# A three-stage decoder layer on one core: the temperature on its own semaphore, a second queue for an x tile, and identity transposes around the first transposes

## The chip, the core and the metric

The kernel runs on one core of a Trainium2 chip. The metric is the device time of one execution in microseconds (us); a smaller one is better. The engines are TensorE (PE), VectorE (DVE), ScalarE (ACT), GpSimd (POOL) and SyncE (SP). Each takes its own instructions strictly in the order in which they are written, and they wait for each other by semaphores only. A wait at the head of an engine's instructions therefore holds everything behind it on that engine.

## The reference

2048 tokens (32 sequences of 64) of width 256 pass through three residual stages: a gated linear recurrence, an attention over a context and the sequence itself, and a mixture of 8 experts.

```python
x = x + attn(layernorm(x))     # xr, y = x W_xy; causal conv of xr; two sigmoid gates;
                               # h_t = a_t h_(t-1) + sqrt(1 - a_t^2) * gate * conv;  (gelu(y) * h) W_resid
x = x + xattn(layernorm(x))    # keys and values: ctx and x; softmax(q k / 16) v, then wo
x = x + ffn(layernorm(x))      # inh = sigmoid(x Wr / temperature); weights of 8 experts from inh;
                               # sum over e of weight_e * (silu(x Wg_e) * (x Wu_e)) Wd_e
```

The recurrence's decay rate is 8 softplus(a_param); the kernel evaluates it on small [128, 2] tiles. The temperature enters only in the third stage, as the scale of a tanh.

## The kernel before

The tokens stand as 16 tiles of 128 rows. They are worked in five blocks of 2, 4, 4, 4 and 2 tiles (`TILES`). The three stages of a block follow each other, and the blocks overlap: while one block is in the experts, the next is in its recurrence or attention. The experts are 40 steps (`STEPS`) of one expert and one block each. Every large product is a sum of three fp32r products of high and low parts (`split_product`, L1125 to L1133); ACT makes the high parts, DVE and POOL the low parts.

The order of the work on each engine is a list of calls written out by hand, one list for each engine. The ones that matter here, with their lines:

- SP issues the loads in a fixed order: the two x tiles of block 0 (L341), the two halves of `w_xy` (L343), `w1` (L345), `w_att` (L346), the context of block 0 into `ctx_in` (L338), the second half of the attention weights into `h_raw` (L348, the weights that the "fold" multiplies), the other x tiles (L349), the router's weights, further contexts and the experts (L327). A load that reuses a buffer waits at SP for the buffer, and holds the loads behind it.
- ACT issues two small loads itself, `channel_vecs` (L599) and the temperature (L600). Both add 16 to one semaphore, `s_vec`.
- DVE begins with `softplus_argument` (L1825), which waits for both small loads, then makes the statistics of the first layer norm (`ln_statistics`, L1607 to L1613), normalizes the tiles (`normalize`, L1625), and makes the low parts of the transposed tiles (`rest_of_t1`, L1631) and of `w_xy` (L1831). `decay_argument` (L1837 to L1844) starts with two steps on the temperature.
- POOL makes the identity (L397, L399), the reciprocal deviations (`inverse_deviation`, L405) and the low parts of the expert weights (`expert_lo`, L429).
- PE's first work is `t1(0)`: four transposes of the two normalized tiles (L1143), two for each half of the columns. Then come `xr(0, c)` (12 matmuls, L1130), the keys of the context (`k_context`, L1122), the gates (L1181), the fold (L1122), `y(0, c)`, values, more keys, and the projection out of the stage, `resid(0, 0)` (L1122). DVE adds that to x (`x1`, L1695), and block 1 begins.

Block 0's recurrence is a chain through four engines: transposes on PE, `take_t1` on ACT, `rest_of_t1` on DVE, `xr` on PE, `take_xr` on ACT, the convolution on DVE (four steps for each half c), the gates on PE, sigmoids, exponentials, tanh, squares, roots and gelu on ACT, the scan on DVE, `resid` on PE.

```python
            def softplus_argument():
                dve.wait_ge(s_vec, 32)
                setup(dve.scalar_tensor_tensor(out=sp[:, 0, :], in0=vec[:, :, 7], scalar=-1.0, in1=vec[:, :, 7],
                                               op0=ALU.mult, op1=ALU.max), last=True)
```

Of the kernel before, what the change touches and what calls it, by code (L numbers as in the profile page):

```python
# [5 lines left out]
ALU = mybir.AluOpType  # L6
# [5 lines left out]
P = 128  # L12
# [92 lines left out]
def decoder_kernel(nc, x, ctx_t, w_xy_d, w_att_d, w_stage1, w_router, channel_vecs, w_experts, temperature, out):  # L105
# [10 lines left out]
    with ExitStack() as stack:  # L116
# [102 lines left out]
        s_vec = sem("vec_in")  # L219
        s_out = sem("out_written")  # L220
# [68 lines left out]
        SETUP_STEPS = 8 + ATANH_TERMS + 4  # L289
# [29 lines left out]
        def _(sp_eng):  # L319
# [20 lines left out]
            for t in range(TILES[0]):  # L340
                sp_eng.dma_start(x_all[:, t, :], x_tiles[:, t, :]).then_inc(s_x0[t], 16)  # L341
# [53 lines left out]
        def _(pool):  # L395
# [47 lines left out]

            for c in range(2):
                inverse_deviation(0, c)
            earlier_experts()
            for c in range(2):
                input_gate(0, c)
            for c in range(2):
                expert_lo(0, c)  # L450
            expert_lo(0, 2)
            inverse_deviation(1, 0)
            for c in range(2):
                input_gate(1, c)
            inverse_deviation(0, 2)
            for c in range(2):
                expert_lo(1, c)
            expert_lo(1, 2)
            inverse_deviation(2, 0)
# [4 lines left out]
            expert_lo(2, 0)  # L464
            rest_of_h(0, 0)
            expert_lo(2, 1)
            inverse_deviation(1, 1)
            for c in range(2):
                input_gate(2, c)
            rest_of_h(1, 0)  # L470
            rest_of_h(2, 0)
            inverse_deviation(0, 3)
            expert_lo(2, 2)
# [17 lines left out]
            for c in range(2):  # L491
                expert_lo(5, c)
            for c in range(2):
                input_gate(3, c)
# [12 lines left out]
            expert_lo(6, 0)  # L507
            input_gate(4, 1)
            expert_lo(6, 1)
            inverse_deviation(2, 3)  # L510
            rest_of_h(8, 0)
            rest_of_h(9, 0)
            inverse_deviation(1, 4)
            for c in range(2):
                round_x3(3, c)
            rest_of_h(9, 1)
            for c in range(2):
                rest_of_x3(3, c)
            rest_of_h(10, 0)
            expert_lo(6, 2)  # L520
            rest_of_h(10, 1)
            rest_of_h(11, 0)
            for c in range(2):
                expert_lo(7, c)
            expert_lo(7, 2)
            for c in range(2):
                rest_of_h(12, c)
# [5 lines left out]
            for c in range(2):  # L533
                rest_of_h(13, c)
            for c in range(2):
# [3 lines left out]
            rest_of_h(17, 0)  # L539
            expert_lo(8, 0)  # L540
            rest_of_h(17, 1)
            rest_of_h(18, 0)
            expert_lo(8, 1)
            expert_lo(8, 2)
# [1681 lines left out]
```

## Time and profile before

| | |
|---|---|
| median of 3 runs | 433.15 us (433.03 to 433.76) |
| the profiled execution, its own time | 433.11 us |
| its span in the profile | 431.4 us |
| TensorE matmuls busy | 413.6 us (96%) |
| VectorE, ScalarE, GpSimd busy | 259.5, 239.1, 177.9 us (60%, 55%, 41%) |
| chain that ended last, by engine | PE 86%, ACT 5%, DVE 5%, issue 2%, DMA 1% |
| DMA | 21.20 MB, 49 GB/s in the mean |

The span is the time between the first and the last instruction that the profiler saw; the execution's own time is 1.7 us longer. Times in the trace are counted from the start of the span. In a row of the timeline the first number is the start, the second how long the instruction (or a run of equal ones, x2, x3) took, and the bracket says how long the engine stood idle before it and what released it. A busy PE is not PE at its peak: the ends of matmuls are modelled, and neighbours overlap in the rows, so how fast matmuls follow each other is read from the distance between starts.

### The profile page before, as it was taken

To read this page: it belongs to the slowest core of one execution; us is meant where nothing else is said; L and a number is where in the kernel's file an instruction comes from. 1 tells how busy PE (TensorE), PEld (TensorE's weight loads), DVE (VectorE), ACT (ScalarE), POOL (GpSimd) and SP (SyncE) were. 2 spreads that over 40 slices of the span, in tenths; PEclk is the share of its full clock that TensorE was granted. 3 is DMA by queue.
4 is the path that set the end of the run, shared out by engine and by line. 5 is a ranking of instruction groups with operands and counts; after the bars stand their busy time and mean duration, and the time that the engine had idled before them with its cause. 6 is when DMAs were issued, how large, how long until landed. Compare 5 with 4: busy or idle time off the path is not lost.

```text
span 431.4 us, 7120 instructions
## 1 busy us (share of the span) xinstructions
PE 413.6 (96%) x2601; PEld 354.9 (82%) x2601; DVE 259.5 (60%) x660; ACT 239.1 (55%) x400; POOL 177.9 (41%) x161
## 2 busy tenths in 40 slices
PE   2988999999999999999999999999999999999996
PEld 1856569778888788988898899898898998989996
DVE  4777788878799868876576357333324432433333
ACT  3786994799478986789536353232234334233321
POOL 1141624154814525152817431642273464254353
PEclk9999999999999999999999999999999999999999
DMA  7805013002200020011002000010020021021202
GB/s 259 280 2 170 1 47 135 16 24 74 68 33 2 0 99 1 2 35 40 2 26 73 2 0 2 3 71 0 2 71 3 2 80 45 0 74 51 96 0 74
DMA packets 11666, 21.20 MB, mean 49 GB/s; under 512 B 1264, under 2 KB 6128, under 8 KB 11632
## 3 DMA queue, kind: packets, MB, share of 16 engines
q1 hardware_dynamic: 11344, 20.75, 14.9%
q8 instruction: 21, 0.34, 0.3%
q14 instruction: 13, 0.11, 0.1%
q10 hardware_dynamic: 288, 0.01, 0.0%
HBM read 18.65 MB, written 2.10 MB: 48 GB/s over the span
## 4 chain that ended last, share of the span: by engine, by line
PE 86%; ACT 5%; DVE 5%; issue 2%; DMA 1%; POOLq 0%; DVEq 0%; POOL 0%; ACTq 0%
PE bank L1130 70%; PE bank L1122 7%; PE bank L1181 2%; PE bank L1143 2%; PE bank L1290 2%; DVE xc L1660 2%; PE bank L1272 1%; DMA temp<-temperature 1%; PE bank L1302 1%; ACT sig L647 1%; DVE xc L1657 1%; ACT a L656 1%; DVE x1t_lo L1631 0%; ACT L656 0%; ACT x3t L625 0%
## 5 line engine op out<-in xcount | busy, mean ns | idle before, releaser
L1130 PE MATMUL bank<-x3t_parts,w_hi 128*128 128x512 f32 (+1 forms) x640 | 167.3, 350 | 0.5 <-ACT keys L688 0.4
L435 POOL TENSOR_TENSOR h_lo<-h_raw,h_hi 128x512 fp32r<-128x512 f32 x64 | 82.4, 1296 | 145.2 <-ACT h_hi L765 145.2
L1130 PEld LDWEIGHTS bank<-x3t_parts,w_hi 128*128 128x128 f32 x640 | 110.2, 189 | 15.7 <-issue 2.0
L1130 PE MATMUL bank<-x3t_parts,w_lo 128*128 128x512 f32 (+1 forms) x320 | 111.1, 347 | 0.0
L1800 DVE TENSOR_TENSOR h_raw<-bank,h_raw 128x512 f32<-128x512 f32 x64 | 43.9, 689 | 96.8 <-ACT h_raw L761 79.7
L761 ACT ACTIVATE h_raw<-bank 128x512 f32<-128x512 f32 x64 | 38.2, 598 | 94.5 <-PE bank L1130 94.3
L1130 PE MATMUL bank<-w_hi,h_hi 128*128 128x256 f32 x256 | 73.7, 288 | 0.1
L1130 PE MATMUL bank<-w_hi,h_lo 128*128 128x256 f32 x256 | 72.2, 282 | 0.0
L1130 PE MATMUL bank<-w_lo,h_hi 128*128 128x256 f32 x256 | 71.8, 280 | 0.0
L1811 DVE SCALAR_TENSOR_TENSOR x_all<-bank,combine,x_all 128x256 f32<-128x256 f32 x128 | 55.1, 478 | 24.1 <-PE bank L1130 23.8
L1130 PEld LDWEIGHTS bank<-x3t_parts,w_lo 128*128 128x128 f32 x320 | 60.6, 189 | 7.8
L429 POOL TENSOR_TENSOR w_lo<-w_raw,w_hi 128x512 fp32r<-128x512 f32 x42 | 53.9, 1302 | 23.6 <-ACT w_hi L757 23.6
L765 ACT ACTIVATE h_hi<-h_raw 128x512 fp32r<-128x512 f32 x64 | 40.0, 630 | 38.2 <-DVE h_raw L1800 38.2
L1130 PEld LDWEIGHTS bank<-w_lo,h_hi 128*128 128x128 f32 x256 | 48.7, 190 | 1.3 <-issue 0.5
L1130 PEld LDWEIGHTS bank<-w_hi,h_hi 128*128 128x128 f32 x256 | 48.1, 188 | 1.7 <-issue 0.7
L1130 PEld LDWEIGHTS bank<-w_hi,h_lo 128*128 128x128 f32 x256 | 47.9, 187 | 0.0
L405 POOL TENSOR_TENSOR rstd<-var_eps,exponent 128x4 f32<-128x4 f32 (+1 forms) x15 | 14.9, 993 | 27.4 <-DVE var_eps L1613 26.6
L757 ACT ACTIVATE w_hi<-w_raw 128x1024 fp32r<-128x1024 f32 (+1 forms) x28 | 23.2, 838 | 3.0 <-DMA w_raw<-w_experts 2.2
L1660 DVE SCALAR_TENSOR_TENSOR xc<-xr_pad,vec,xc 128x512 f32<-128x512 f32 (+1 forms) x30 | 21.3, 710 | 2.8
L412 POOL TENSOR_TENSOR sig<-xc,sig 128x512 f32<-128x512 f32 (+1 forms) x10 | 11.1, 1119 | 28.0 <-ACT sig L647 28.0
L1625 DVE TENSOR_SCALAR xn<-x_all,mv,rstd 128x256 f32<-128x256 f32 x48 | 20.3, 481 | 2.9 <-POOL rstd L405 2.9
L1143 PE MATMUL bank<-ident,xn 128*128 128x128 f32 x96 | 13.6, 280 | 8.2 <-DVE xn L1625 7.4
(145 smaller groups left out, 602.1 us busy)
## 6 DMA issues: line engine op xcount, KB each, us to landing
w_raw<-w_experts SPq DMA_DIRECT2D x14, 512.0 KB, 3.5
w_raw<-w_experts SPq DMA_DIRECT2D x14, 256.0 KB, 2.8
out<-x_all SPq DMA_DIRECT2D x8, 256.0 KB, 3.3
x_all<-x SPq DMA_DIRECT2D x1, 1792.0 KB, 11.5
ctx_in<-ctx_t SPq DMA_DIRECT2D x3, 512.0 KB, 4.7
h_raw<-ctx_t SPq DMA_DIRECT2D x2, 512.0 KB, 6.1
ctx_in<-ctx_t SPq DMA_DIRECT2D x3, 256.0 KB, 3.2
w_raw<-w_xy SPq DMA_DIRECT2D x2, 256.0 KB, 4.0
```

The costliest lines, as they stand in the source:

```text
L429: pool.tensor_tensor(w_lo[:, load % 2, at], w_raw[:, at], w_hi[:, load % 2, at].bitcast(F32), ALU.subtract).then_inc(wlo_done.sem, 1)
L435: pool.tensor_tensor(hidden(h_lo, n, f), hidden(h_raw, n, f), hidden(h_hi, n, f).bitcast(F32), ALU.subtract).then_inc(hlo_done.sem, 1)
L757: act.activation(w_hi[:, load % 2, cols], w_raw[:, cols], ACT.Copy).then_inc(whi_done.sem, 1)
L761: act.activation(hidden(h_raw, n, f), hidden_bank(n, f, 0), ACT.Silu).then_inc(silu_done.sem, 1)
L765: act.activation(hidden(h_hi, n, f), hidden(h_raw, n, f), ACT.Copy).then_inc(hhi_done.sem, 1)
L1122: last = pe.matmul(dst, lhs(k), rhs(k), start=(k == 0), stop=(k == C - 1))
L1130: last = pe.matmul(dst, p(k), q(k), start=(n == 0), stop=(n == 3 * C - 1))
L1143: last = pe.transpose(dst[c][:, chunk(t)], xn[n][:, t, chunk(c)], ident[:])
L1625: dve.tensor_scalar(xn[n][:, t, :], x_all[:, START[b] + t, :], mv[:, n, t, 0:1], rstd[:, n, t:t + 1], ALU.subtract, ALU.mult).then_inc(ln_ ...
L1660: ins = dve.scalar_tensor_tensor(out=view, in0=src, scalar=vec[:, c, i:i + 1], in1=view, op0=ALU.mult, op1=ALU.add)
L1800: dve.tensor_tensor(hidden(h_raw, n, f), hidden_bank(n, f, 1), hidden(h_raw, n, f), ALU.mult)\
L1811: dve.scalar_tensor_tensor(out=x_all[:, at, :], in0=down_bank(n, half)[:, D * (t % 2):D * (t % 2) + D], scalar=combine[:, at, e:e + 1], in ...
```

## The change

- The temperature gets a semaphore of its own, `s_temp`. Its two steps on DVE leave `decay_argument` and become `half_inverse_temperature`, called after `decay_rates`; the first tanh that uses the result waits for `s_half`.
- The second x tile of block 0 is loaded from ACT's queue, between the two small loads, instead of SP's.
- `keep_busy(n)` transposes the identity n times into a PSUM bank that is free then, and nobody reads it. PE runs 20 such transposes before `t1(0)` and 6 between `t1(0)` and `xr(0, 0)`.
- The lists of calls of all five engines are written in another order, from block 0 to the last experts. The number of other instructions is the same.

```diff
-            for t in range(TILES[0]):
-                sp_eng.dma_start(x_all[:, t, :], x_tiles[:, t, :]).then_inc(s_x0[t], 16)
+            sp_eng.dma_start(x_all[:, 0, :], x_tiles[:, 0, :]).then_inc(s_x0[0], 16)
...
-            for c in range(2):
-                load_expert(0, c)
+            load_expert(0, 0)
+            load_context(2)
+            load_expert(0, 1)
             for c in range(2):
                 load_expert(1, c)
-            load_context(2)
...
             act.dma_start(vec[:], channel_vecs).then_inc(s_vec, 16)
-            act.dma_start(temp[:], temperature.partition_broadcast(P)).then_inc(s_vec, 16)
+            for t in range(1, TILES[0]):
+                act.dma_start(x_all[:, t, :], x_tiles[:, t, :]).then_inc(s_x0[t], 16)
+            act.dma_start(temp[:], temperature.partition_broadcast(P)).then_inc(s_temp, 16)
...
+            def keep_busy(count):
+
+                pe.wait_ge(s_ident, 2)
+                for n in range(count):
+                    pe.transpose(pS[1][:, 0:P], ident[:], ident[:])
...
+            keep_busy(20)
             t1(0)
+            keep_busy(6)
             for c in range(2):
                 xr(0, c)
-            k_context(0, 0)
+            for c in range(2):
+                k_context(0, c)
             gates(0, 0)
-            k_context(0, 1)
+            fold(0)
             gates(0, 1)
-            fold(0)
...
-                dve.wait_ge(s_vec, 32)
+                dve.wait_ge(s_vec, 16)
...
+            def half_inverse_temperature():
+                dve.wait_ge(s_temp, 16)
+                dve.reciprocal(half_inv_temp[:], temp[:]).then_inc(s_half, 1)
+                dve.wait_ge(s_half, 1)
+                dve.tensor_scalar(half_inv_temp[:], half_inv_temp[:], 0.5, None, ALU.mult).then_inc(s_half, 1)
...
             rest_of_w_xy(0)
             for c in range(2):
                 rest_of_t1(0, c)
+            rest_of_w_xy(1)
             decay_argument()
-            rest_of_w_xy(1)
...
             decay_series()
             decay_rates()
+            half_inverse_temperature()
```

How the order moves, at the three places of which the prediction speaks. On PE at the start (L1143, in the changed file L1148, are the transposes of `t1(0)`; L1155 the transposes of `keep_busy`; L1130 and L1135 the first of the 12 matmuls of `xr`), before:

```order
L1143 MATMUL bank6<-ident,xn1 128x128 x2
L1143 MATMUL bank7<-ident,xn1 128x128 x2
L1130 MATMUL bank6<-x1t_hi,w_xy_hi 128x256
L1130 MATMUL bank6<-x1t_lo,w_xy_hi 128x256
L1130 MATMUL bank6<-x1t_hi,w_xy_lo 128x256
```

and with the change:

```order
L1155 MATMUL bank5<-ident 128x128 x20
L1148 MATMUL bank6<-ident,xn1 128x128 x2
L1148 MATMUL bank7<-ident,xn1 128x128 x2
L1155 MATMUL bank5<-ident 128x128 x6
L1135 MATMUL bank6<-x1t_hi,w_xy_hi 128x256
```

PE has 26 transposes of the identity more: 20 before the first real transposes and 6 behind them. A little later on PE, from the keys of block 0's context (`ctx_in,w_att`) over the gates (`xc,w1`) to the fold (`w_att,h_raw`), before:

```order
L1122 MATMUL bank0<-ctx_in,w_att 128x256 x2
L1181 MATMUL bank6<-xc,w1 128x256
L1181 MATMUL bank7<-xc,w1 128x256
L1122 MATMUL bank1<-ctx_in,w_att 128x256 x2
L1181 MATMUL bank6<-xc,w1 128x256
L1181 MATMUL bank7<-xc,w1 128x256
L1122 MATMUL bank2<-w_att,h_raw 128x256 x4
```

and with the change:

```order
L1127 MATMUL bank0<-ctx_in,w_att 128x256 x2
L1127 MATMUL bank1<-ctx_in,w_att 128x256 x2
L1190 MATMUL bank6<-xc,w1 128x256
L1190 MATMUL bank7<-xc,w1 128x256
L1127 MATMUL bank2<-w_att,h_raw 128x256 x4
L1190 MATMUL bank6<-xc,w1 128x256
L1190 MATMUL bank7<-xc,w1 128x256
```

The second keys have moved ahead of the first gates, and the fold in between the two halves of the gates. On POOL, from the second half of block 0's gated input (`sig<-xc,sig`) to the low parts of the second expert (`w_lo`), before:

```order
L412 TENSOR_TENSOR sig<-xc,sig 128x256 x2
L429 TENSOR_TENSOR w_lo<-w_raw,w_hi 128x512 x3
L405 TENSOR_TENSOR rstd<-var_eps,exponent 128x2
L412 TENSOR_TENSOR sig<-xc,sig 128x512 x2
L405 TENSOR_TENSOR rstd<-var_eps,exponent 128x4
L429 TENSOR_TENSOR w_lo<-w_raw,w_hi 128x512 x3
```

and with the change:

```order
L413 TENSOR_TENSOR sig<-xc,sig 128x256 x2
L430 TENSOR_TENSOR w_lo<-w_raw,w_hi 128x512 x2
L406 TENSOR_TENSOR rstd<-var_eps,exponent 128x2
L430 TENSOR_TENSOR w_lo<-w_raw,w_hi 128x512
L413 TENSOR_TENSOR sig<-xc,sig 128x512
L430 TENSOR_TENSOR w_lo<-w_raw,w_hi 128x512
```

The reciprocal deviation of block 0's second layer norm (`rstd`, 128x2) now stands before the third piece of the first expert's low parts instead of behind it.

On ACT the parallel moves are: `take_kctx(0, 0)` between the two `take_xr(0, c)`, and `take_fold(0)` from behind the squares of block 0 to a place between its two pairs of sigmoids; the first rounding of `w_xy` ahead of `softplus_exp`; and, around block 1, both pieces of `expert_hi(0, ...)` ahead of `take_vctx(0, 0)`, both pieces of `expert_hi(1, ...)` ahead of the first sigmoid, and both `decay_of(1, c)` ahead of `exponentials(0)`.

## Rows read from the trace of the kernel before

**Rows 1.** The page's 40 equal slices: the granted clock of TensorE.

```profile
PEclk9999999999999999999999999999999999999999
```

**Rows 2.** A stretch: length; busy us of PE, PEld, DVE, ACT, POOL; clock, DMA.

```profile
40.00:423.00 383.00, 380.32 (x2442) 328.65 (x2442) 229.56 (x574) 213.57 (x353) 167.69 (x142) 1.00 0.11 35
```

**Rows 3.** The timeline of the first 10 us: identity, loads by SP, the first chain.

```profile
1.27 0.29 POOL L399 TENSOR_SCALAR_AFFINE_SELECT ident<-ident 128x128 f32<-128x128 f32 x1 [0.24 <-POOL ident L397]
...
3.63 0.62 SPq L338 DMA_DIRECT2D ctx_in<-ctx_t  x1
4.29 0.67 SPq L348 DMA_DIRECT2D h_raw<-w_attention  x1
4.78 0.16 DVE L1826 SCALAR_TENSOR_TENSOR sp<-vec 128x2 f32<-128x2 f32 x1 [4.78 <-DMA temp<-temperature]
4.86 0.74 DVE L1607 BATCH_NORM_STATS2 stats<-x_all 128x6 f32<-128x256 f32 x2
...
5.62 1.33 ACT L773 ACTIVATE w_xy_hi<-w_raw 128x512 fp32r<-128x512 f32 x2 [0.45 <-DMA w_raw<-w_xy]
...
7.42 1.13 PE L1143 MATMUL bank<-ident,xn 128*128 128x128 f32 x4 [7.42 <-DVE xn L1625]
...
8.16 0.81 ACT L605 ACTIVATE x1t_hi<-bank 128x256 fp32r<-128x256 f32 x2 [1.21 <-PE bank L1143]
```

**Rows 4.** DMA issues of the first us: KB each, median us from issue to landing.

```profile
x_all<-x SPq DMA_DIRECT2D x1, 128.0 KB, 2.3
...
x_all<-x SPq DMA_DIRECT2D x1, 128.0 KB, 3.3
temp<-temperature ACTq DMA_DIRECT2D x1, 0.5 KB, 3.5
```

**Rows 5.** The timeline of PE, 9 to 22 us: `xr`, gates, `y`, fold.

```profile
9.57 0.55 PE L1130 MATMUL bank<-x1t_hi,w_xy_hi 128*128 128x256 f32 x1 [1.02 <-DVE x1t_lo L1631]
...
12.06 0.41 PE L1130 MATMUL bank<-x1t_hi,w_xy_lo 128*128 128x256 f32 x1
...
14.01 1.10 PE L1181 MATMUL bank<-xc,w 128*128 128x256 f32 x4 [0.36 <-issue]
...
18.88 0.28 PE L1130 MATMUL bank<-x1t_lo,w_xy_hi 128*128 128x256 f32 x1
...
20.06 0.27 PE L1130 MATMUL bank<-x1t_hi,w_xy_lo 128*128 128x256 f32 x1
...
20.17 1.89 PE L1122 MATMUL bank<-w_att,h_raw 128*128 128x256 f32 x8
...
21.89 0.38 PE L1122 MATMUL bank<-w_att,ctx_in 128*128 128x256 f32 x1
```

**Rows 6.** The chain that ended last, in order: start, us, what.

```profile
16.10 0.68 PE bank L1181 x2
...
21.34 0.48 ACT qk_hi L682
...
31.48 1.30 DVE var_eps L1613
...
70.85 0.87 PE bank L1143 x8
```

**Rows 7.** DMA issues: context and fold weights of block 0, us to landing.

```profile
h_raw<-w_attention SPq DMA_DIRECT2D x1, 512.0 KB, 6.9
ctx_in<-ctx_t SPq DMA_DIRECT2D x1, 256.0 KB, 6.3
```

**Rows 8.** POOL's first `w_lo`, and all `var_eps` of DVE (ns: min/median/max).

```profile
29.03 3.73 POOL L429 TENSOR_TENSOR w_lo<-w_raw,w_hi 128x512 fp32r<-128x512 f32 x3 [5.67 <-ACT w_hi L757]
...
L1613 DVE TENSOR_SCALAR var_eps<-mv x15: 169/172/1299, 5.9 to 236.4; 128x4 f32<-128x4 f32 x9, 128x2 f32<-128x2 f32 x6
```

**Rows 9.** ACT in block 0's attention: `decay_of(1, 0)`, then `take_tp(0)`.

```profile
47.05 0.72 ACT L656 ACTIVATE a<-sig,neg_decay 128x512 f32<-128x512 f32 x1
...
49.62 0.38 ACT L725 ACTIVATE probs_t<-bank 128x256 f32<-128x256 f32 x1 [0.35 <-PE bank L1279]
```

More of the change, by code:

```diff
@@ L538, in _ @@
             rest_of_h(16, 0)
[L539 to L544, printed above, removed]
-            rest_of_h(18, 1)
+            for c in range(2):
+                rest_of_h(17, c)
+            for c in range(2):
+                rest_of_h(18, c)
+            for c in range(2):
+                expert_lo(8, c)
             for c in range(2):
@@ L554, in _ @@
                 rest_of_h(23, c)
-            for c in range(2):
-                expert_lo(9, c)
-            expert_lo(9, 2)
             rest_of_h(24, 0)
@@ L560, in _ @@
                 rest_of_h(25, c)
-            expert_lo(10, 0)
+            for c in range(2):
+                expert_lo(10, c)
             for c in range(2):
@@ L799, in _ @@
             take_fold(1)
+            for c in range(2):
+                expert_hi(0, c)
             take_vctx(0, 0)
@@ L1003, in _ @@
             silu(12, 0)
+            for c in range(2):
+                expert_hi(7, c)
+            round_h(12, 0)
             take_vnew(4, 0)
@@ L1079, in _ @@
                 round_h(29, c)
+            expert_hi(11, 0)
+            silu(30, 0)
             expert_hi(11, 1)
-            for c in range(2):
-                silu(30, c)
+            silu(30, 1)
             for c in range(2):
@@ L1106, in _ @@
                 round_h(36, c)
-            expert_hi(13, 0)
+            for c in range(2):
+                expert_hi(13, c)
             silu(37, 0)
-            expert_hi(13, 1)
             round_h(37, 0)
@@ L1378, in _ @@
             v_context(1, 0)
-            xr(1, 0)
+            for c in range(2):
+                xr(1, c)
             t2(0)
-            xr(1, 1)
             v_context(1, 1)
@@ L1391, in _ @@
             attend(0)
+            for c in range(2):
+                y(1, c)
             k_context(2, 1)
-            y(1, 0)
             k_context(3, 0)
-            y(1, 1)
             t3(0)
@@ L1398, in _ @@
             router(0)
-            for c in range(2):
-                k_context(4, c)
+            k_context(4, 0)
             logits_transpose(0)
+            k_context(4, 1)
             for c in range(2):
@@ L1409, in _ @@
             down(0)
-            xr(2, 0)
+            for c in range(2):
+                xr(2, c)
             t2(1)
-            xr(2, 1)
             for c in range(2):
@@ L1460, in _ @@
                 y(3, c)
-            half_of_gate_up(6, 0)
+            for c in range(2):
+                half_of_gate_up(6, c)
             t3(2)
-            half_of_gate_up(6, 1)
             for c in range(2):
@@ L1489, in _ @@
                 y(4, c)
-            half_of_gate_up(9, 0)
+            for c in range(2):
+                half_of_gate_up(9, c)
             t3(3)
-            half_of_gate_up(9, 1)
             resid(4, 0)
@@ L1511, in _ @@
             down(11)
+            half_of_gate_up(13, 0)
             attend(4)
-            for c in range(2):
-                half_of_gate_up(13, c)
+            half_of_gate_up(13, 1)
             down(12)
@@ L2005, in _ @@
             gelu_times(3, 1)
-            x1(3, 0)
             for c in range(2):
                 gated_up(6, c)
-            x1(3, 1)
+            for c in range(2):
+                x1(3, c)
             ln_statistics(1, 3)
@@ L2028, in _ @@
             for c in range(2):
-                accumulate(7, c)
-            for c in range(2):
                 conv(4, 1, c)
@@ L2033, in _ @@
             conv(4, 1, 3)
+            for c in range(2):
+                accumulate(7, c)
             softmax_sum(3)
@@ L2153, in _ @@
             gated_up(35, 0)
-            gated_up(36, 0)
             accumulate(34, 0)
-            gated_up(36, 1)
+            for c in range(2):
+                gated_up(36, c)
             accumulate(34, 1)
```

453 lines of the change are left out of this document (225 added, 228 removed).

## The prediction

> **What bounds the kernel now.** I read the stretches first. From 40 to 423 us TensorE is busy 380.3 of 383.0 us [rows 2]: only 2.7 us of idle time are left there for any order to win, and a date moved at 40 us is carried to the end by PE's own work. The start is another matter. The reader should see in the timeline that PE does nothing until 7.42 us, and that block 0 then runs as a chain through ACT and DVE, with PE waiting in between, until block 1's products fill PE from the mid thirties on. So I price the change where block 0's chain moves, and ask at the end what the rest gives back.
>
> Two waits of that chain are to be seen. DVE's first instruction waits 4.78 us for the temperature [rows 3], which it does not need; that load landed 3.5 us after its issue, while the first x tile needed 2.3 us [rows 4]. And PE is slow at first: the 12 matmuls of `xr` start 0.226 us apart (12.06 less 9.57, by 11), while in `y`, of the same form, ten steps from 18.88 to 20.06 are 0.118 us each [rows 5]. 256 columns in 0.226 us is TensorE's lower level of 1.2 GHz, in 0.118 us its upper of 2.4. The granted clock reads full throughout [rows 1], so here the distances decide and not that row. Before `xr` the engine had stood idle to 7.42 us, done four transposes and waited 1.02 us. By the gates at 14.01 us it had risen: four matmuls take 1.10 us there, and the eight of the fold at the upper level 1.89 [rows 5].
>
> **The change part by part.**
>
> *Temperature and second tile.* DVE no longer waits for the temperature. The statistics of the first tile can then run before the second tile is there, and the start is set by the second tile. It takes the place of the temperature on ACT's queue, so its issue starts where that of the temperature did: 3.5 us before the landing that released DVE at 4.78, so at 1.2 us. It lands 2.3 us (the first tile) to 3.5 us (the temperature in that place) later [rows 4], at 3.5 to 4.7 us; I take the middle of the two tiles (2.3 and 3.3), 2.8 us, so 4.0. Before, the second statistics began near 5.2 us (half of 0.74 us behind 4.86) [rows 3]. That is 1.15 us earlier, between 0.4 and 1.6. What is late next is ACT: the rounding of `w_xy` waits for its load and ends at 6.95 us (5.62 plus 1.33), and `take_t1(0, 0)` stands behind it; before, that started at 8.16 us [rows 3]. So no more than 1.2 us can be had. The sum takes **1.15 us**; `xr` starts at 8.4. The temperature's two steps on DVE are as many as before, and now lie behind the decay rates, where DVE is ahead of ACT: nothing. The DMA more on ACT's queue is covered by ACT's wait for `w_xy` [rows 3]; without that cover it would cost one issue, 0.6 us as SP's do [rows 3].
>
> *The 26 identity transposes.* Eight transposes at the upper level take 0.87 us in the chain [rows 6], 0.11 each; at the lower level twice that, 0.22. Twenty take at most 4.4 us from the identity's end at 1.56 us [rows 3], to 6.0 us. The first real transposes come 1.15 us earlier than 7.42, at 6.3: no cost. The six between take 0.65 to 1.3 us in a gap of 1.02 us [rows 5]: nothing to 0.3 us. What they can buy is the clock. No row shows PE with transposes alone, so the gain has two bounds: nothing, and `xr` at 0.118 us. Its first half, six matmuls for which the convolution waits, then ends 6 x 0.108 = **0.65 us** earlier. I take that end, because in the kernel before the clock rose while PE worked on, and here PE works on from 1.6 us.
>
> *Keys, gates and fold in another order.* With 1.15 and 0.65 the convolution ends 1.8 us earlier, and the gates could start at 12.2 and 14.3 us instead of 14.01 and 16.10 [rows 5, 6]. Both pairs of keys are done by then: `xr` to 9.8, and the fold's eight matmuls take 1.72 us (21.89 less 20.17) [rows 5], so eight matmuls of keys end at 11.5. Their context must be there at 9.8; it landed 6.3 us after 3.63, at 9.9 [rows 3, 7], and SP now has one issue less ahead of it. The fold now stands between the gates: 12.2 plus 1.10 plus 1.72 is 15.0, so the second gates start at 15.0 and not 14.3. Its weights landed at 11.2 us (4.29 plus 6.9) [rows 3, 7], before 13.3. ACT takes the fold first (0.48 us [rows 6] and the way to it), so the sigmoids start at 15.7 where they started near 16.8 (16.10 plus 0.68): of 1.8 us, 1.1 stay. In exchange `take_fold(0)` leaves the chain behind the squares, where it stood for 0.48 us at 21.34 [rows 6]: plus 0.5. Together **1.6 us** at the end of block 0's recurrence.
>
> *POOL's order.* `var_eps` of block 0's second layer norm took 1.30 us on the chain at 31.48 [rows 6], and a `var_eps` takes 0.17 in the median [rows 8]. It ended as POOL's three pieces of `w_lo` ended (29.03 plus 3.73) [rows 8]: it could not run beside them. Now `rstd` stands before the third piece. Two pieces take 2.5 us; even at the old distance they end at 29.03 - 1.6 + 2.5 = 29.9 us, when `var_eps` comes (31.48 - 1.6). **1.1 us**, bounds 0 and 1.1.
>
> *ACT around block 1.* `decay_of(1, 1)` moves ahead of the softmax's exponentials. It is as long as `decay_of(1, 0)`, 0.72 us, and `take_tp(0)` had 0.35 us of idle time [rows 9]; so `attend(0)` on PE comes 0.4 us later: **minus 0.4**. I cost the remaining moves in the order at nothing: PE covers them, and if it does not, they can add idle time without a row of before showing it, or win up to the 2.7 us of [rows 2].
>
> **Sum.** 1.6 + 1.1 - 0.4 = 2.3 us, off the profiled execution's own 433.11 us (span 431.4 and 1.7 around it; the median of the runs is 433.15): **430.8 us**. Its own range: with the tile at 4.7 us and half a `var_eps`, 432.1; with half of the idle time won too and no 0.4, 429.1.
>
> **The rivals.**
>
> *The clock stays low through `xr` (the transposes do not do what they are there for).* For it: nothing in the trace shows that transposes raise it. Then `xr` runs from 8.4 to 11.1; the rise comes as long after its start as before, by 12.9 (14.01 less 1.15); one pair of keys at half speed ends at 12.8, the other at 13.7; the keys now stand ahead of the gates, so these end at 14.8, the fold at 16.5, the sigmoids start at 17.2, 0.4 later than now. With 0.5, 1.1 and -0.4 the gain is 0.8: **432.3 us**, 431.5 to 433.2.
>
> The Trainium skill's page "TensorE: Matmul & The Clock Gate", section "Part 4: PE-mode transpose", says that the full clock does not engage for transposes. No run so far shows whether it holds here; by that rule the time would be that of this rival.
>
> *The order gives it back.* DVE and ACT are busy 230 and 214 us of the 383 [rows 2], more in the blocks' overlap, and hundreds of calls changed places. Were PE's idle time from 40 us to double, 2.7 us, little is left: **433.3 us**. Against it: PE has had work in hand nearly all the time.
>
> *Slower: the clock rises and falls again, or rises late.* The place is PE from 8.4 us. At the upper level `xr`, keys, gates and fold are 1.4 + 1.72 + 1.1 + 1.72 = 5.9 us of work, now all ahead of the second sigmoids. If PE stays low until a date R, the fold ends later than 8.4 + 5.9 = 14.3 by half of R less 8.4. The sigmoids come 0.7 us behind the fold; for no gain at all they may come at 16.8 + 0.5 + 1.1 - 0.4 = 18.0, the fold's end then being 17.3, which is R = 14.4; a loss of 0.87 us (the 0.2% that a measurement of this kernel can tell from no change) needs R = 16.2. The clock was up by 14.01 before, with less work on PE. At R = 17: **434.4 us**.
>
> **How the numbers follow.** Forecast 0.55, the low clock 0.23, the order gives it back 0.12, slower 0.10. The range 429.1 to 433.2 reaches over the first two and most of the third. Over 0.2% faster means under 432.3: the forecast nearly whole, half of the low clock, a little of the third: 0.68. Within 0.2%: the other half and most of the third, 0.20. Slower: 0.12.
>
> **What would show it.** DVE's first instruction before 4 us and `take_t1(0, 0)` near 7.0. `xr` at steps of 0.118 us; 0.226 would be the first rival. Second gates near 15.0, sigmoids near 15.7. A `var_eps` of 0.17 us before block 1. PE's idle time from 40 us still near 2.7. The forecast is wrong if `xr`'s steps stay at 0.226, if `var_eps` still waits for POOL, or if idle time on PE appears behind 40 us.

## The result

The changed kernel is slower: 437.48 us in the median of five runs (435.87 to 438.27), where the kernel before took 433.22 beside it (433.03 to 433.76). The ratio is 1.0089, with an interval from 1.0078 to 1.0101: 4.3 us lost. The prediction was 430.8 us, and its range ended at 433.2.

### The profile page after: what moved, and what is told of

The parts are those of the page before. It is cut to its first block, busy times and chain, and to the rows that moved or that the text cites. A ratio compares the mean times of both kernels' runs of the same rounds, so it can differ in the third digit from the quotient of the medians.

```text
span 435.7 us, 7172 instructions
## 1 busy us (share of the span) xinstructions
PE 419.7 (96%) x2627; PEld 358.3 (82%) x2627; DVE 259.8 (60%) x660; ACT 239.2 (55%) x400; POOL 176.3 (40%) x161
## 4 chain that ended last, share of the span: by engine, by line
PE 61%; DVE 1%; ACT 1%; issue 0%; POOLq 0%; DVEq 0%; ACTq 0%
PE bank L1135 56%; PE bank L1127 2%; PE bank L1148 1%; PE bank L1281 1%; PE bank L1299 1%; PE bank L1190 0%; POOLq L116 0%; ACT L645 0%; DVE sig L1694 0%; PE bank L1311 0%; DVE sig L1701 0%; DVE x_all L1706 0%; DVE h_raw L1811 0%; DVE sig L1691 0%; PE bank L1288 0%
## 5 line engine op out<-in xcount | busy, mean ns | idle before, releaser
L1135 PE MATMUL bank<-x3t_parts,w_hi 128*128 128x512 f32 (+1 forms) x640 | 167.5, 350 | 0.7 <-ACT keys L691 0.6
L1135 PEld LDWEIGHTS bank<-x3t_parts,w_hi 128*128 128x128 f32 x640 | 110.0, 189 | 16.8 <-issue 2.7
L1135 PE MATMUL bank<-x3t_parts,w_lo 128*128 128x512 f32 (+1 forms) x320 | 111.1, 347 | 0.0
L1135 PE MATMUL bank<-w_hi,h_hi 128*128 128x256 f32 x256 | 73.3, 286 | 0.3 <-DVE x_all L1706 0.2
L1135 PE MATMUL bank<-w_hi,h_lo 128*128 128x256 f32 x256 | 72.2, 282 | 0.0
L1135 PE MATMUL bank<-w_lo,h_hi 128*128 128x256 f32 x256 | 71.8, 281 | 0.0
L1135 PEld LDWEIGHTS bank<-x3t_parts,w_lo 128*128 128x128 f32 x320 | 60.6, 189 | 7.8
L1135 PEld LDWEIGHTS bank<-w_hi,h_hi 128*128 128x128 f32 x256 | 48.2, 188 | 2.4 <-issue 1.1
L1135 PEld LDWEIGHTS bank<-w_lo,h_hi 128*128 128x128 f32 x256 | 48.6, 190 | 1.0 <-issue 0.2
L1135 PEld LDWEIGHTS bank<-w_hi,h_lo 128*128 128x128 f32 x256 | 47.9, 187 | 0.0
L1636 DVE TENSOR_SCALAR xn<-x_all,mv,rstd 128x256 f32<-128x256 f32 x48 | 21.4, 503 | 5.0 <-POOL rstd L406 4.7
L1618 DVE BATCH_NORM_STATS2 stats<-x_all 128x6 f32<-128x256 f32 x48 | 17.2, 414 | 1.1 <-DMA x_all<-x 0.8
```

The lines of the kernel that those rows point to most:

```text
L1135: last = pe.matmul(dst, p(k), q(k), start=(n == 0), stop=(n == 3 * C - 1))
L1618: dve.bn_stats(stats[:, n, t, :], x_all[:, START[b] + t, :]).then_inc(ln_stats[n].sem, 1)
L1636: dve.tensor_scalar(xn[n][:, t, :], x_all[:, START[b] + t, :], mv[:, n, t, 0:1], rstd[:, n, t:t + 1], ALU.subtract, ALU.mult).then_inc(ln_ ...
```

## The profile after

The profiled execution took 437.48 us, with a span of 435.7. Busy times hardly differ from before: PE 419.7 us (26 transposes more), DVE 259.8, ACT 239.2, POOL 176.3. So the loss must be looked for in dates, and I read the trace in order of time.

**The head did what it was to do.** The timeline of the first 10 us (the answers to rows 3 and 5 of before; the first two rows are the 20 identity transposes of `keep_busy`, cut in two by the window):

```profile
1.61 2.82 PE L1155 MATMUL bank<-ident 128*128 128x128 f32 x12 [1.61 <-POOL ident L400]
...
4.23 1.15 PE L1155 MATMUL bank<-ident 128*128 128x128 f32 x8
...
3.21 0.16 DVE L1837 SCALAR_TENSOR_TENSOR sp<-vec 128x2 f32<-128x2 f32 x1 [3.21 <-DMA vec<-channel_vecs]
...
4.51 0.43 DVE L1618 BATCH_NORM_STATS2 stats<-x_all 128x6 f32<-128x256 f32 x1 [0.80 <-DMA x_all<-x]
...
6.66 0.87 PE L1148 MATMUL bank<-ident,xn 128*128 128x128 f32 x4 [1.28 <-DVE xn L1636]
...
7.53 0.64 ACT L608 ACTIVATE x1t_hi<-bank 128x256 fp32r<-128x256 f32 x2
...
8.83 0.36 PE L1135 MATMUL bank<-x1t_hi,w_xy_hi 128*128 128x256 f32 x1 [0.65 <-DVE x1t_lo L1642]
...
10.20 0.27 PE L1135 MATMUL bank<-x1t_hi,w_xy_lo 128*128 128x256 f32 x1
```

DVE starts at 3.21 us where it waited until 4.78 [rows 3], and its next wait is the one for the second tile. `t1(0)` starts 0.76 us earlier. The 12 matmuls of `xr` follow each other in 0.125 us (10.20 less 8.83, by 11), where they took 0.226 [rows 5]: TensorE is at 2.4 GHz here, not at 1.2. The second gates start at 15.25 us instead of 16.10 [rows 6], and `resid(0, 0)`, the end of block 0's recurrence, at 26.32 instead of 27.73: 1.41 us are won there.

**At block 1 the gain is lost.** The timeline of POOL, DVE and PE from 25 us (`w_lo` is made by `expert_lo(0, c)`, `xn` by `normalize(0, 1)`, `x_all` by `x1(0, 0)`; PE's rows are `t1(1)` and the eight matmuls behind it):

```profile
25.93 2.74 POOL L430 TENSOR_TENSOR w_lo<-w_raw,w_hi 128x512 fp32r<-128x512 f32 x2 [4.22 <-ACT w_hi L762]
...
26.18 3.28 DVE L1636 TENSOR_SCALAR xn<-x_all,mv,rstd 128x256 f32<-128x256 f32 x4
29.39 0.68 DVE L1657 TENSOR_TENSOR vo_lo<-bank,vo_hi 128x512 fp32r<-128x512 f32 x1
29.99 0.68 DVE L1706 TENSOR_TENSOR x_all<-bank,x_all 128x512 f32<-128x512 f32 x1
...
31.70 0.17 DVE L1624 TENSOR_SCALAR var_eps<-mv 128x2 f32<-128x2 f32 x1
...
30.72 1.09 PE L1148 MATMUL bank<-ident,xn 128*128 128x128 f32 x8 [2.41 <-DVE x_all L1706]
31.65 3.52 PE L1127 MATMUL bank<-w_att,h_raw 128*128 128x256 f32 x8
```

The same `xn` and the same `t1(1)` in the kernel before:

```profile
27.59 1.38 DVE L1625 TENSOR_SCALAR xn<-x_all,mv,rstd 128x256 f32<-128x256 f32 x4
...
30.50 1.10 PE L1143 MATMUL bank<-ident,xn 128*128 128x128 f32 x8 [0.78 <-DVE x_all L1695]
```

The four pieces of `xn` with the change, in the view by tile (ns: min/median/max):

```profile
L1636 DVE TENSOR_SCALAR xn<-x_all,mv,rstd x4: 401/876/1366, 26.2 to 29.1; 128x256 f32<-128x256 f32 x4
```

The `var_eps` that took 1.30 us [rows 6] takes 0.17, as forecast. But `w_lo` now starts at 25.93 us instead of 29.03 [rows 8], since ACT starts on `w_hi` at 24.79 us instead of 27.90, and it runs beside `normalize(0, 1)`. Those four pieces took 1.38 us before; now they take 3.28. The reader should see the spread from 0.40 to 1.37 us among equal pieces, with a median half way: two of the four last as long as a piece of `w_lo` (2.74 us for two). `x1(0, 0)` stands behind them on DVE, PE waits 2.41 us for it instead of 0.78, and the eight matmuls behind `t1(1)` take 3.52 us where eight of that form took 1.89 [rows 5].

The granted clock by stretches (length; busy us of PE, PEld, DVE, ACT, POOL; PEclk, DMA) shows why, and what is lost later:

```profile
30.00:35.00 5.00, 4.28 (x17) 3.56 (x18) 4.12 (x11) 1.58 (x3) 1.93 (x2) 0.68 0.33 97
...
40.00:423.00 383.00, 378.18 (x2406) 324.29 (x2406) 226.40 (x570) 211.81 (x349) 163.36 (x140) 1.00 0.11 35
```

From 30 to 35 us the granted clock is 0.68 in the mean: it was at its lower level for some 3.2 of these 5 us. It fell after the two waits of PE (1.23 us ahead of `resid(0, 0)`, 2.41 us ahead of `t1(1)`). It need not have done so each time: of the five executions of the changed kernel, the one with a mean granted clock of 1.000 took 435.87 us, and the four with 0.995 or 0.996 took 437.11 to 438.27. Behind 40 us PE is idle 4.82 us where it was idle 2.68 [rows 2].

**And behind block 1 more is lost at single places.** PE's rows of four of them, `attend(0)` (the weighted values of block 0's attention), `k_new(1)` (block 1's own keys), `resid(2, 0)` (the end of block 2's recurrence) and `scores(3)` (block 3's attention scores), have waits of 0.85, 0.43, 0.43 and 0.78 us. In the kernel before, the first was 0.56 us and the others were not there. The last:

```profile
180.26 0.98 PE L1281 MATMUL bank<-keys,x2t 128*64 128x128 f32 x14 [0.78 <-ACT keys L708]
```

## The experiments

The two theories at first: the head wins and the new order loses (A), or the head itself does harm, by a clock that falls later (B). The table is made from the starts of PE's groups in each profile: how much later (+) or earlier (-) than before, in us. g(b) are the second gates of block b, "gates" the first ones of block 1.

| | t1(0) | g(0) | t1(1) | gates | attend(0) | g(2) | attend(2) | attend(3) | scores(4) |
|---|---|---|---|---|---|---|---|---|---|
| before, start | 7.42 | 16.10 | 30.50 | 39.73 | 50.15 | 85.50 | 144.11 | 189.57 | 222.88 |
| the change | -0.76 | -0.84 | +0.22 | +0.94 | +1.23 | +2.51 | +2.98 | +4.00 | +4.05 |
| e1 head | -0.64 | -1.46 | -1.46 | -2.29 | -2.29 | -2.27 | -2.28 | -2.26 | -2.22 |
| e4 order | -0.01 | +1.88 | +2.94 | +2.11 | +2.40 | +3.46 | +3.93 | +4.98 | +5.03 |
| e5 bridge | -0.56 | -0.79 | +0.29 | -0.55 | -0.26 | +0.80 | +1.27 | +2.35 | +2.38 |
| e6 expert_hi back | -0.52 | +0.10 | -0.46 | -1.30 | -1.01 | +0.05 | +0.53 | +1.55 | +1.60 |
| e9 scores(3) | -0.64 | +0.03 | -0.52 | -1.36 | -1.07 | -0.02 | +0.47 | +0.39 | +0.44 |
| e11 early order | -0.59 | +0.08 | -0.48 | -1.32 | -0.45 | -0.43 | -0.41 | -0.41 | -0.38 |
| e12 expert_hi alone | -0.56 | -1.39 | +1.18 | +1.89 | +1.89 | +1.88 | +1.89 | +1.89 | +1.92 |
| e10 longer head | -0.23 | -1.05 | -1.05 | -1.02 | -1.03 | -1.04 | -1.01 | -0.97 | -0.95 |
| e13 with rstd early | -0.26 | -1.09 | -1.09 | -1.94 | -1.92 | -1.91 | -1.92 | -1.88 | -1.84 |

### Head and order apart

e1 is the kernel before with the head alone: the transposes, the temperature's semaphore, the second tile on ACT's queue.

> The head alone (temperature on its own semaphore, second x tile on ACT's queue, 26 identity transposes) in the order of the kernel before. Theory A (the head wins, the new order loses): the first transposes start 0.7 to 0.8 us earlier as in the changed kernel, xr runs at 0.118 us a step, resid(0, 0) starts near 26.3 and the time is about 431.8 us, 1.4 under the kernel before. Theory B (the head itself does the harm, by a clock that falls later): TensorE's clock falls near 31 us as in the changed kernel and the time is 434 us or more.

431.84 us, ratio 0.9964 [0.9951, 0.9976]. The head alone wins 1.7 us, and its clock does not fall again until the end. e4 is the change without its head:

```diff
-            keep_busy(20)
+            pe.wait_ge(s_ident, 2)
             t1(0)
-            keep_busy(6)
...
-                dve.wait_ge(s_vec, 16)
+                dve.wait_ge(s_vec, 16); dve.wait_ge(s_temp, 16)
```

with both x tiles on SP's queue again.

> The changed kernel's order on all engines with the head of the kernel before (temperature and both x tiles waited for as before, no transposes added). Theory A: the order carries the whole loss, the normalization of block 1's tiles takes 3.3 us beside POOL's w_lo instead of 1.4, PE waits over 2 us before t1(1): 437 to 439 us. Theory B: near 433 us.

438.38 us, ratio 1.0115 [1.0101, 1.0129]. The order alone loses 4.8 us: `xn` takes 3.28 us there too, PE waits 2.40 us ahead of `t1(1)`, and the clock stays up all the same. Theory A holds: the order carries the loss. The two parts add up to 3.1 us lost, though, and the change lost 4.3. The 1.2 us between them would fit the fall of the clock, which the profile of e4 does not have (three of its four executions have a mean clock of 1.000). Whether the head makes the fall more likely is not shown. The head's two parts, alone, are e2 (26 transposes in the kernel before) and e3 (temperature and tile in the kernel before):

> The 26 identity transposes alone in the kernel before. Theory A: the clock is up before xr, xr at 0.118 us a step, the time 0.65 us under the kernel before, near 432.5 us. Theory B: the early rise is followed by a fall in PE's waits near 28 to 31 us, and the time is 434 us or more.

> Temperature and second x tile alone in the kernel before, no transposes added. Both theories: DVE starts at 3.2 us, the first transposes at 6.7, xr at 0.226 us a step; 0.7 us under the kernel before, near 432.5 us. If it is not faster, the first chain is set by something else, the rounding of w_xy.

e2: 432.87 us, 0.9979 [0.9969, 0.9988]. e3: 433.42, 0.9997 [0.9988, 1.0005], no difference; `t1(0)` comes 0.46 us earlier, but the second gates only 0.02, because the clock rose later against the work: the four matmuls of the first gates take 1.80 us there, 1.10 in before [rows 5]. Together the two are worth 1.7 us, alone 0.7 and 0.1, the latter within the noise. In e2's profile the clock was low during `xr`, as its stretch from 9 us shows:

```profile
9.00:12.40 3.40, 3.09 (x13) 3.06 (x14) 2.57 (x11) 0.48 (x2) 0.00 (x0) 0.51 1.07 385
```

### The move that makes the collision

e6 is the change with one ACT move undone, e12 the head with that move alone:

```diff
+            take_vctx(0, 0)
+            take_kctx(1, 0)
             for c in range(2):
                 expert_hi(0, c)
-            take_vctx(0, 0)
-            take_kctx(1, 0)
```

> The changed kernel with ACT's two expert_hi(0, c) put back behind take_vctx(0, 0) and take_kctx(1, 0), one move. Theory (w_lo on POOL runs beside normalize(0, 1) on DVE and doubles it, and everything up to the fall of the clock follows from this one move; the later waits are losses of their own): w_lo starts near 27.5, xn takes about 1.4 us where it took 3.28, t1(1) starts near 28.8 (30.72), the clock stays up, gates(1, 0) starts near 37.5 (40.66), and from there on 3.1 us are lost as now; the time is 434.5 us. Rival (the later waits are a consequence of block 1 being late): they go too, and the time is that of the head alone, 431.5. Rival (xn is slow for another reason): no change, 437.5.

> The kernel before with the change's head and one move of the change's order: ACT's two expert_hi(0, c) ahead of take_vctx(0, 0) and take_kctx(1, 0). Theory (this move alone brings POOL's w_lo beside normalize(0, 1)): w_lo starts 1.2 to 1.7 us earlier than the 27.57 us of the head alone, xn takes over 3 us where it took 1.38, PE waits 2.4 us ahead of t1(1) where it waited 0.79, t1(1) starts 1.6 us later than 29.04, and the time is 433.4 us, or 434.9 in runs in which the clock falls in that wait. Rival (xn is slowed by something else of the new order): 431.8 as with the head alone.

e6: 435.23 us, 1.0042 [1.003, 1.0054], 2.2 us better than the change. e12: 435.08, 1.0046 [1.0034, 1.0058], 3.2 us worse than the head alone. DVE, POOL and PE of e12:

```profile
26.20 4.22 DVE L1636 TENSOR_SCALAR xn<-x_all,mv,rstd 128x256 f32<-128x256 f32 x4
...
25.95 4.01 POOL L430 TENSOR_TENSOR w_lo<-w_raw,w_hi 128x512 fp32r<-128x512 f32 x3 [3.92 <-ACT w_hi L762]
...
31.68 1.09 PE L1148 MATMUL bank<-ident,xn 128*128 128x128 f32 x8 [3.35 <-DVE x_all L1706]
32.61 3.51 PE L1127 MATMUL bank<-w_att,h_raw 128*128 128x256 f32 x8
```

With POOL's order of before, three pieces of `w_lo` follow each other, and `xn` grows with them, to 4.22 us; the head alone has:

```profile
26.13 1.38 DVE L1636 TENSOR_SCALAR xn<-x_all,mv,rstd 128x256 f32<-128x256 f32 x4
...
27.57 3.76 POOL L430 TENSOR_TENSOR w_lo<-w_raw,w_hi 128x512 fp32r<-128x512 f32 x3 [5.61 <-ACT w_hi L762]
```

The one move is enough to make the collision, the wait and, in this profile, the fall of the clock. Undoing it takes all three away: in e6 `xn` takes 1.38 us, from 27.13 us, `w_lo` starts behind it, and PE's wait is that of before.

```profile
30.04 1.10 PE L1148 MATMUL bank<-ident,xn 128*128 128x128 f32 x8 [0.78 <-DVE x_all L1706]
```

I had expected 433.4 us for e12, with two pieces in mind, or 434.9 where the clock falls in that wait. Four of its five executions have a mean granted clock of 0.991 to 0.996 and took 435.01 to 436.15 us, close to the second figure. The fifth, with 1.000, took 435.03; why it was not faster is open, since it was not profiled. e6 came out as late as it did partly because its clock rose only during `xr`; its stretch from the second gates to `t1(1)` is 13.84 us, against 14.40 in before and 15.47 in the change.

The Trainium skill's page "SBUF — State Buffer", section "SBUF: two separate sides", says that the pair of ports which VectorE and GpSimd share is an exclusive lock: between a GpSimd instruction and a VectorE instruction in a two-port mode or with two inputs in SBUF, whichever starts first holds the pair for its whole length, and the other fully blocks. The trace agrees in the times: two pieces of `xn` in the change, three in e12, last as long as a piece of `w_lo`, and the free ones 0.40 us. That it is the ports which hold them, no run here shows.

e5 is the change with `keep_busy(18)` between `resid(0, 0)` and `t1(1)`, to part the idle time from the fall of the clock:

> The changed kernel with 18 more identity transposes on PE between resid(0, 0) and t1(1), in the 2.41 us for which PE stands idle there. Theory (the idle time itself and the fall of the clock are two separate losses, the fall worth what the stretch from t1(1) to gates(1, 0) grew by): the clock does not fall at 31.8 us, the idle time stays, t1(1) stays near 30.7 and gates(1, 0) starts 0.7 us earlier than in the changed kernel (40.66), at about 39.9; the time is 0.7 us less than the 437.5 us of the changed kernel, 436.8. Rival (the fall costs half of its 3.41 us in full): 435.8. Rival (the fall is not worth anything, PE waits for DVE there anyway): 437.5.

436.34 us, 1.0071 [1.0057, 1.0085], 1.1 us better than the change. `t1(1)` starts as late (30.79), but the eight matmuls behind it are back at 1.89 us:

```profile
28.21 2.13 PE L1155 MATMUL bank<-ident 128*128 128x128 f32 x18
30.79 1.09 PE L1148 MATMUL bank<-ident,xn 128*128 128x128 f32 x8 [0.45 <-DVE x_all L1707]
31.72 1.89 PE L1127 MATMUL bank<-w_att,h_raw 128*128 128x256 f32 x8
```

From `t1(1)` to the gates of block 1 it is 8.39 us, 9.95 in the change: in this profile the fall is worth 1.56 us, near the rival's 1.7 and twice my 0.7, which had overlooked the gain of POOL's move in the same stretch. The medians differ by 1.1; two of e5's six executions have a mean clock of 0.996 and took 437.2 and 437.5 us, the other four 435.6 to 436.8. A second comparison needs no transposes. In the profile of e7 (below), which differs from the change only far behind this place, PE waits as long and the clock stays up:

```profile
31.03 1.09 PE L1148 MATMUL bank<-ident,xn 128*128 128x128 f32 x8 [2.40 <-DVE x_all L1706]
31.96 1.89 PE L1127 MATMUL bank<-w_att,h_raw 128*128 128x256 f32 x8
```

Its stretch from `t1(1)` to the gates is 8.37 us; in e4, where the clock stays up too, it is 8.39.

### The losses behind block 1

In the change, e4, e5 and e6, the lag grows by 2.9 to 3.1 us from block 1's gates to `scores(4)` (the table's columns), whatever the kernel was late or early by: so the rival that it follows from a late block 1 falls. e11 has the head and the change's order only as far as block 1's gates, with `expert_hi` back, and the order of before from there:

> The kernel before with the change's head and the change's order up to block 1's gates on PE, ACT, POOL and DVE (keys, gates and fold, take_fold(0), inverse_deviation(1, 0) ahead of the third w_lo, xr(1) ahead of t2(0)), but with ACT's expert_hi(0, c) where before has them; from there on the order of before. Theory (the change's order loses by that one ACT move and by seven later places, the rest of its early part is worth about nothing: fold costs the second gates 0.6 us and gives 0.6 back behind the squares): 431.8 us as with the head alone, no idle time on PE from 40 us that before does not have. Rival (the early part makes block 1 late in a way that shows only later): 433 to 435. Rival (the early part is worth its 0.5 and 1.1 us, as the prediction had it): 430.3.

432.6 us, 0.9983 [0.9973, 0.9992]. From `attend(0)` on nothing more is lost. Behind the head alone it lags in its profile by a clock that rose late (g(0) +0.08) and by a new wait of 0.60 us for a convolution step ahead of block 1's second gates, at the seam of the two orders. The early part brings nothing: the fold costs the second gates 0.57 us (from the first ones 2.66 us in the change, 2.09 in e1) and gives 0.56 back behind them (the 13.84 against 14.40 us above). e7 puts one PE move back in the change:

```diff
+            for c in range(2):
+                xr(4, c)
             scores(3)
             v_new(3, 0)
-            for c in range(2):
-                xr(4, c)
```

> The changed kernel with PE's xr(4, 0) and xr(4, 1) put back ahead of scores(3), one move. Theory (each later wait is a place where a product that covered ACT's copies was moved behind the product that needs them): the 0.78 us of idle time ahead of scores(3) go, attend(3) and all that follows start 0.6 to 0.8 us earlier, the time is 436.8 us. Rival (the gap only moves to the next place where PE waits): 437.5.

441.03 us, 1.0189 [1.0165, 1.0212]: a miss. PE now waits for a low part that the new order of DVE makes later, and the clock falls behind this wait (0.76 in the mean from 180 to 187 us):

```profile
181.46 0.39 PE L1135 MATMUL bank<-x1t_hi,w_xy_hi 128*128 128x256 f32 x1 [3.37 <-DVE x1t_lo L1642]
```

From `attend(2)` to `attend(3)` the lag grows by 5.2 us in e7, by 1.0 in the change. In e9 the same place has the order of before on PE, DVE and ACT together, on top of e6:

> The kernel of the run with ACT's expert_hi(0, c) put back (435.2 us), and around scores(3) the order of before on three engines together: PE's xr(4, 0) and xr(4, 1) ahead of scores(3), DVE's rest_of_t1(4, 1) right behind rest_of_t1(4, 0) and gated_up(7, 1) ahead of route_weights(2), ACT's take_xr(4, c) around expert_hi(6, 0). Theory (the wait of 0.78 us there comes from the place's own order; with PE's move alone xr(4) waited 3.4 us for rest_of_t1(4, 1), which the new order of DVE puts behind gated_up(7, 1)): no idle time ahead of xr(4) or of scores(3), what is lost between scores(2) and attend(3) falls from 1.0 us to about 0, and the time is 434.4 us. Rival (DVE and ACT are late there for other reasons, so that the wait only moves): 435.2 or more.

433.49 us, 1.0004 [0.9996, 1.0013]. The wait ahead of `scores(3)` is gone, and the lag that grew from +0.53 to +1.55 between `attend(2)` and `attend(3)` in e6 goes from +0.47 to +0.39. One place, mended on three engines, is worth 1.1 us in the trace, 1.7 in the medians. In e14, on top of e9, ACT's `round_h(1, 0)` stands behind the sigmoids of block 2 again:

> The kernel of the run with scores(3) mended (433.5 us), and one more ACT move of the change's order undone: round_h(1, 0) behind the sigmoids of block 2's first gates. Theory (the wait ahead of k_new(1) is a collision too: POOL's h_lo of that step, 1.27 us from 80.0 us, runs beside a convolution step of DVE that takes 1.57 us instead of 0.75, and the low part that k_new(1) needs stands behind it): the convolution step takes 0.75 us there, the 0.43 us of idle time ahead of k_new(1) go, and the time is 433.1 us. Rival (DVE is late there because of its own new order, conv and rest_of_t2 in turn): k_new(1) waits as before, 433.5 us. Rival (h_lo comes too late for the down product of that step): a new wait ahead of it, 434.

433.78 us, 1.0001 [0.9992, 1.001]. The wait was a collision too. A convolution step of DVE in e9 beside POOL's `h_lo` (the low part of an expert's hidden values):

```profile
80.28 1.57 DVE L1671 SCALAR_TENSOR_TENSOR xc<-xr_pad,vec,xc 128x512 f32<-128x512 f32 x1
...
80.03 1.27 POOL L436 TENSOR_TENSOR h_lo<-h_raw,h_hi 128x512 fp32r<-128x512 f32 x1 [7.32 <-ACT h_hi L770]
```

and in e14, where `h_lo` starts at 82.69 us:

```profile
79.40 0.74 DVE L1671 SCALAR_TENSOR_TENSOR xc<-xr_pad,vec,xc 128x512 f32<-128x512 f32 x1
```

The wait ahead of `k_new(1)` goes, and from `attend(0)` to block 2's second gates the lag grows by 0.39 us instead of 1.05. But by `attend(2)` it has grown by 1.35 (e9: 1.54): most is given back at the next products, and the time does not show it. The collision has in part only moved: `h_lo` now runs beside a small step of DVE's routing, which took 0.17 us in e9.

```profile
82.97 1.07 DVE L1793 TENSOR_SCALAR fsum<-fsum 128x2 f32<-128x2 f32 x1
```

The mechanism is shown, a gain is not.

### A better version

e8 is the head with one of POOL's moves, e10 the head with 30 and 10 transposes, e13 both:

```diff
+            inverse_deviation(1, 0)
             expert_lo(0, 2)
-            inverse_deviation(1, 0)
```

> The kernel before with the change's head (transposes of the identity, temperature with its own semaphore, second tile on ACT's queue) and one move of the change's order: POOL's inverse_deviation(1, 0) ahead of expert_lo(0, 2). Theory (the move is worth what PE waits for there): rstd starts at 30.3 where it started at 31.29 with the head alone, t2(0) and the gates of block 1 lose their 0.49 us of idle time, and the time is 0.5 us under the 431.8 us of the head alone: 431.3. Rival (the move alone was sound and is worth its whole 1.0 us): 430.8. Rival (w_lo's third piece then runs beside normalize(1, 0) and doubles it): 432 to 433.

> The kernel before with the change's head alone, with 30 and 10 transposes of the identity where the change has 20 and 6. Theory (what is left of the head's spread is the clock, which fell once more in some executions while PE stood idle ahead of and behind the first transposes): with less idle time there the clock stays up from its first rise in every run, and the time is 431.3 us, within a narrower spread than 430.9 to 432.7. Rival (the additional transposes stand in the way of t1(0) and xr): t1(0) starts up to 1 us later than 6.8, 432.5 us.

> The kernel before with the change's head, 30 and 10 transposes of the identity, and POOL's inverse_deviation(1, 0) ahead of expert_lo(0, 2). Theory (the move makes sure that var_eps runs between two pieces of w_lo, and is worth the 0.85 us by which the stretch from t1(1) to gates(1, 0) was shorter in the profiles in which it did, 8.4 against 9.25 us): var_eps takes 0.17 us, that stretch 8.4 us, and the time is 430.9 us against 431.8 of the longer head alone. Rival (each of the three gives the same 431.8, since something else releases block 1's gates): 431.8.

e8: 431.8 us, 0.9964 [0.9952, 0.9977]: no gain over the head alone. In its profile the clock was low during `xr`. Its stretch from `t1(1)` to block 1's gates has the 8.37 us that the theory asked for, but e1's profile had 8.39 without the move. e10: 431.76, 0.9965 [0.9952, 0.9977]: no gain over the head and, with 430.9 to 432.4, hardly a narrower spread. In its profile `t1(0)` came 0.4 us later, and `var_eps` ran into a piece of `w_lo`:

```profile
30.43 1.30 DVE L1624 TENSOR_SCALAR var_eps<-mv 128x2 f32<-128x2 f32 x1
```

e13: 431.27 us (430.84 to 431.35), 0.9945 [0.9931, 0.9958], the lowest median of all, though its interval overlaps those of e1, e8 and e10:

```profile
27.94 2.50 POOL L430 TENSOR_TENSOR w_lo<-w_raw,w_hi 128x512 fp32r<-128x512 f32 x2 [5.61 <-ACT w_hi L762]
30.65 0.70 POOL L406 TENSOR_TENSOR rstd<-var_eps,exponent 128x2 f32<-128x2 f32 x1 [0.21 <-DVE var_eps L1624]
31.31 1.27 POOL L430 TENSOR_TENSOR w_lo<-w_raw,w_hi 128x512 fp32r<-128x512 f32 x1
...
30.40 0.17 DVE L1624 TENSOR_SCALAR var_eps<-mv 128x2 f32<-128x2 f32 x1
```

Between e10 and e13 the only difference is that move; from `t1(1)` to block 1's gates it is 9.26 us in the one and 8.37 in the other. The medians differ by 0.5, and the ranges overlap. In e1's profile the same 0.85 us were won by luck: its `var_eps` fell between two pieces.

## Why the prediction was wrong

**Temperature and second tile, 1.15 us.** `t1(0)` came 0.76 us earlier. The tile landed 3.3 us after its issue and not 2.8, inside the bounds of 2.3 to 3.5. ACT was late next, as said, and later than said: its second rounding of `w_xy` waited for the load until 6.99 us, and `take_t1(0, 0)` started at 7.53, not near 7.0. `xr` started at 8.83 and not at 8.4. What the term did not say: alone it is worth nothing (e3), because the clock does not rise earlier with it.

**The transposes, 0.65 us.** `xr` ran at 0.125 us a step. The end I took was the right one in this profile, and the first rival did not come true there. That is in part luck, a matter of the execution: in the profiles of the 13 kernels with these transposes, `xr` ran wholly at 2.4 GHz in eight and began at 1.2 in five (in e6, e9 and e11 the clock rose only during `xr`, in e2 and e8 it had risen and fallen again), which cost some 0.9 us at the first gates (13.5 us in e6, e9 and e11 against 12.6 in the change, e1 and e14).

**Keys, gates and fold, together 1.6 us.** The second gates started at 15.25 (15.0 forecast), the sigmoids at 15.95 (15.7), and `resid(0, 0)` 1.41 us earlier. The fold's 1.72 us between the gates and its 0.5 us off the chain were both right. Against the head alone (`resid(0, 0)` 1.47 us earlier) the new order of this part brings nothing.

**POOL's order, 1.1 us.** `var_eps` took 0.17 us, and the move is worth 0.9 us in the profiles (e13 less e10), 0.5 in the medians, within their spread. In the change it is there (8.4 us in e4, e5 and e7 for the stretch that took 9.23 in before), and covered up.

**ACT around block 1, minus 0.4.** `attend(0)` lost 0.29 us against the gates of block 1, and the wait ahead of it was 0.85 us instead of 0.56. The later order has it each time, e11 with the order of before at that place does not.

**The step that failed** is the next sentence: "I cost the remaining moves in the order at nothing: PE covers them". Three things were in them. First, `expert_hi(0, c)`, moved ahead on ACT, started `w_lo` 3.1 us earlier, where block 0 itself came 1.4 earlier, and so beside `normalize(0, 1)`: 1.9 us on DVE, 1.63 us more of idle time for PE ahead of `t1(1)`. The rows that price it were in hand [rows 6, 8]: I had read from them that `var_eps` cannot run beside `w_lo`, and did not ask which other work of DVE stands where `w_lo` would go. Second, in the profiled execution the clock fell behind that wait: 1.56 us. Third, the later places: 3.1 us. The sum by the starts: 1.41 won, 1.63 lost, 0.85 won by POOL's move, 1.56 lost, which is the +0.94 of the table, and 3.1 more to `scores(4)`: +4.05.

**The rivals.** "The order gives it back" had the mechanism of the third: it supposed that PE's idle time behind 40 us would double, by 2.7 us, and it grew by 2.1 (4.82 less 2.68). Of these, 0.48 us are the wait for block 1's gates, which lies ahead of 40 us in before (39.73) and behind it in the change (40.67). The starts say 3.1: nearly half of what was lost there stands in rows that show PE as busy. The rival left out the first two. The slower rival had a clock that falls again, but at 8.4 us and from PE's own gaps there; it fell at 31.8, through a wait that another engine made.

What stays open: of the later 3.1 us, 1.1 are mended by restoring one place (e9), and another place is shown to be a collision whose removal is mostly given back (e14). The waits ahead of `attend(0)`, the first gate-up product and `resid(2, 0)` were not tried one by one; e11 shows only that all of it belongs to the order behind block 1's gates.

## What to carry to other kernels

When a list of calls is reordered, price a move by what it starts, not by where it stands: an early copy on ACT releases a POOL instruction, and that one decides when DVE can work. Look for the rows in which an instruction of DVE has its usual time and one far above it: the long one names the POOL work that must not be beside it, and any move that brings these two together costs whole instructions. And undo such a move on all engines of the place together: one list alone put back cost 3.5 us more, a fall of the clock included (e7).

## What the runs showed of the hardware

Transposes of the identity alone raised TensorE's clock. In the changed kernel the first twelve start 0.218 us apart (4.23 less 1.61, by 12) and the last eight are over in 1.15 us, before any other work of PE. The Trainium skill's page "TensorE: Matmul & The Clock Gate", section "Part 4: PE-mode transpose", says that the full clock does not engage for transposes; here the measurement says otherwise. It does not come at the same date each time: in the profiles of e6, e9 and e11 all 20 transposes and the first matmuls of `xr` ran at the lower level.

Nor is a wait of a given length a sure cause of a fall. The clock fell after PE's wait of 2.41 us in the change, of 3.35 us in e12 and of 3.37 us in e7, did not fall after one of 2.40 in the profiles of e4 and e7, and in e8 it fell behind one of 1.69 us ahead of `t1(0)`, as its stretch from 8 us shows:

```profile
8.00:11.00 3.00, 3.00 (x15) 2.75 (x14) 2.00 (x8) 0.62 (x3) 0.00 (x0) 0.50 1.03 402
```

DVE's operations are not all held beside POOL. In e10, two `BATCH_NORM_STATS2` and an addition that reads PSUM ran beside `w_lo` in their usual 0.75 and 0.69 us, while `TENSOR_SCALAR` from SBUF (`xn` in the change, `var_eps` in e10) and, in e9, a `SCALAR_TENSOR_TENSOR` from SBUF lasted past the end of the POOL instruction.
